# Two chained cross-attention layers: the first layer's product accumulated into the second layer's sums, q and k stacked by SBUF-to-SBUF transfers

### Which function is being tuned?

```python
# layer 0, per batch; CI = 128
g_x     = (g_w @ ctx + g_b).T
theta_x = (theta_w @ x + theta_b).T
phi_x   = phi_w @ ctx + phi_b
y  = ((theta_x @ phi_x / 512) @ g_x).T
wy = w_w @ y + w_b
x1 = bn_gamma * (wy - bn_mean) * rsqrt(bn_var + eps) + bn_beta + x
# layer 1; D = 32
q = (x1.T @ Wq.T) + bq
k = Wk @ ctx + bk
v = Wv @ ctx + bv
out = v @ softmax(q @ k, axis=2).T + x1
```

### What was edited?

- `x1` is no longer made. `wy` is written into the banks of the attended sums (`start` on its first product), `attend` adds to them, and `save_out` adds a second copy of x (`res_sb`, loaded from HBM again) and a combined shift.
- q is taken from x and from theta: Wq x, plus `t1_q`^T theta, where `t1_q` is 32 more columns of the `t1` product. Both are in float32 with four column tiles of 128 columns.
- k is projected the same way, from unsplit ctx and weights, instead of as a split product.
- The high and low parts of q and k are stacked by 12 SBUF-to-SBUF transfers each per batch, issued on the SP queue; `scores` multiplies 96 rows instead of 128.
- Projections run two batches ahead, v has three buffers, and the loop is unrolled in Python.

```diff
+            def stack_quarters(dst, parts, kinds, done):
+                for r, kind in enumerate(kinds):
+                    for g in range(GROUPS):
+                        sp.dma_start(dst[r * D:(r + 1) * D, g * P:(g + 1) * P].bitcast(F32),
+                                     parts[g * D:(g + 1) * D, kind, :].bitcast(F32)).then_inc(done, 16)
+            def stack_q(n):
+                sp.wait_ge(ql_saved, n + 1)
...
+                stack_quarters(q_st, q_parts, (0, 1, 0), q_stacked)
+            for b in SLOTS:
+                if exists(b + 1):
+                    stack_q(b + 1)
+                if exists(b + 2):
+                    stack_k(b + 2)
...
+                    load_x(b + 3)
...
+                    load_ctx(b + 4)
+                if exists(b):
+                    for c in range(CK):
+                        sp.wait_ge(out_saved, CK * b + c + 1)
+                        sp.dma_start(out_rows[b, c], out_sb[b % 2][:, c, :]).then_inc(stored[b % 2], 16)
+                    if exists(b + 2):
+                        load_res(b + 2)
...
-            def save_x1(a, c):
-                dve.wait_ge(wy_ready, count(a, CK, c + 1))
...
-                nc.vector.scalar_tensor_tensor(x1[a.parity][:, c, :], bank(a, f"wy{c}")[:], bn_shift[:, c:c + 1],
-                                               x_sb[a.parity][:, c, :], ALU.add, ALU.add).then_inc(x1_saved, 1)
...
+                nc.vector.scalar_tensor_tensor(out_sb[n % 2][:, c, :], pv_ps[c][:], out_shift[:, c:c + 1],
+                                               res_sb[n % 2][:, c, :], ALU.add, ALU.add).then_inc(out_saved, 1)
...
-                split_product(k_ps[:], [((wk_h[:, kk, :], wk_l[:, kk, :]), (ctx_h[p][:, kk, :], ctx_l[p][:, kk, :]))
-                                        for kk in range(CK)]).then_inc(k_ready, 1)
...
+                for kk in range(CK):
+                    for g in range(GROUPS):
+                        done = nc.tensor.matmul(k_ps[g * D:(g + 1) * D, 0:P], wk[:, kk, :],
+                                                ctx_sb[n % 2][:, kk, g * P:(g + 1) * P],
+                                                start=(kk == 0), stop=(kk == CK - 1), tile_position=(0, g * D))
+                done.then_inc(k_ready, 1)
...
-                nc.tensor.matmul(bank(a, "t1")[:, 0:C], mt[:], ww[:], start=True, stop=True).then_inc(t1_ready, 1)
+                nc.tensor.matmul(t1_ps[:, 0:T1], mt[:], ww[:], start=True, stop=True).then_inc(t1_ready, 1)
...
+            def project_q(n):
...
+                for kk in range(CK):
+                    for g in range(GROUPS):
+                        nc.tensor.matmul(q_ps[g * D:(g + 1) * D, 0:P], wq[:, kk, 0:D],
+                                         x_sb[n % 2][:, kk, g * P:(g + 1) * P],
+                                         start=(kk == 0), stop=False, tile_position=(0, g * D))
+                pe.wait_ge(thetal_saved, n + 1)
+                pe.wait_ge(t1l_saved, n + 1)
+                for part in (theta_h, theta_l):
+                    for g in range(GROUPS):
+                        done = nc.tensor.matmul(q_ps[g * D:(g + 1) * D, 0:P], t1_q[:],
+                                                part[n % 2][:, g * P:(g + 1) * P].bitcast(F32),
+                                                start=False, stop=(part is theta_l), tile_position=(0, g * D))
+                done.then_inc(q_ready, 1)
...
+            def scores(n):
+                pe.wait_ge(q_stacked, A_STACK * (n + 1))
+                pe.wait_ge(k_stacked[n % 2], A_STACK * (n // 2 + 1))
...
+                split_product(pv_ps[c][:], [((t1_h[p][:, cols], t1_l[p][:, cols]), (theta_h[p][:], theta_l[p][:]))], last=False)
...
+                elif exists(a):
...
+                        transpose_probs(b)
+                        product_wy(b, 0)
+                        product_wy(b, 1)
+                        project_pgv(a, 0)
+                    attend(b, 0)
+                    project_pgv(a, 1)
+                    scores(b + 1)
+                    attend(b, 1)
+                    project_pgv(a, 2)
+                    project_pgv(a, 3)
+                    project_theta(a, range(0, HALF))
+                    product_mt(a)
+                    project_theta(a, range(HALF, WHOLE))
+                    product_t1(a)
+                    if exists(a + 1):
+                        project_k(a + 1)
+                    project_q(a)
```

More of the change, by code:

```diff
@@ L17 @@
-from collections import namedtuple
 from contextlib import ExitStack
@@ L35 @@
 COLS = 15
[L38 to L51, removed]
 def xattn_kernel(nc, x, ctx, vectors, w_pgv, w_pack_a, w_pack_b, CI, D, out):
     B, C, N = x.shape
-    A_COLS, B_COLS = w_pack_a.shape[1], w_pack_b.shape[1]
-    CK, NT, REP = C // P, N // P, P // D
+    CK, NT, GROUPS = C // P, N // P, P // D
     PG = 2 * CI
-    assert CI == P and N == 512 and PG + C == 512 and REP == NT and B % 2 == 0
+    STACK = 3
+    T1 = C + D
+    assert CI == P and N == 512 and PG + C == 512 and GROUPS == NT
     x_rows = x.rearrange("b (k p) n -> b p k n", p=P)
@@ L79, in xattn_kernel, with pgv_ps, pt_ps @@
         ring_ps = [ps(f"ring_ps{r}") for r in range(2)]
[L80 to L90, removed]
+        k_ps, q_ps = pv_ps
+        theta_ps, mt_ps, t1_ps = ring_ps[0], ring_ps[1], ring_ps[1]
+        def pgv_ps(j):
+            return ring_ps[j % 2]
+        def pt_ps(i, n):
+            return [ring_ps[0], ring_ps[1], s_ps[0], s_ps[1]][i] if n == B - 1 else s_ps[i]
         vec = sb("vec", [P, COLS])
-        pack_a = sb("pack_a", [P, A_COLS])
-        pack_b = sb("pack_b", [P, B_COLS])
+        pack_a = sb("pack_a", [P, CK * D + CK * P + PG + P])
+        pack_b = sb("pack_b", [P, 2 * CK * CI])
         def views(pack, widths):
@@ L122, in xattn_kernel @@
         x_sb = [sb(f"x_sb{p}", [P, CK, N]) for p in range(2)]
+        res_sb = [sb(f"res_sb{p}", [P, CK, N]) for p in range(2)]
         ctx_sb = [sb(f"ctx_sb{p}", [P, CK, N]) for p in range(2)]
@@ L129, in xattn_kernel @@
         phig = sb("phig", [P, NT, PG])
-        theta_h = sb("theta_h", [P, N], F32R)
-        theta_l = sb("theta_l", [P, N], F32R)
+        theta_h = [sb(f"theta_h{p}", [P, N], F32R) for p in range(2)]
+        theta_l = [sb(f"theta_l{p}", [P, N], F32R) for p in range(2)]
         mt = sb("mt", [P, CI])
[L133 to L140, removed]
+        t1_h = [sb(f"t1_h{p}", [P, C], F32R) for p in range(2)]
+        t1_l = [sb(f"t1_l{p}", [P, C], F32R) for p in range(2)]
+        t1_q = sb("t1_q", [P, D])
+        v_h = [sb(f"v_h{p}", [P, NT, C], F32R) for p in range(3)]
+        v_l = [sb(f"v_l{p}", [P, NT, C], F32R) for p in range(3)]
+        k_parts = [sb(f"k_parts{p}", [P, 2, P], F32R) for p in range(2)]
+        q_parts = sb("q_parts", [P, 2, P], F32R)
         k_st = [sb(f"k_st{p}", [P, N], F32R) for p in range(2)]
@@ L174, in xattn_kernel @@
[L174 to L180, removed]
@@ L199, in is_at_most @@
[L199 to L208, removed]
+        vh_saved, thetah_saved, mt_saved, t1h_saved = sem("vh_saved"), sem("thetah_saved"), sem("mt_saved"), sem("t1h_saved")
+        kh_saved, qh_saved = sem("kh_saved"), sem("qh_saved")
@@ L240, in _ @@
-            run_slots(sp, slot)
+            load_ctx(1)
+            load_x(1)
+            load_res(0)
+            load_res(1)
+            for b in SLOTS:
[3 more added lines that the diff above has]
+                    stack_k(b + 2)
+                if exists(b + 1) and exists(b + 3):
+                    sp.wait_ge(q_ready, b + 2)
+                    sp.wait_ge(x_l_done, b + 2)
+                    load_x(b + 3)
+                if exists(b + 4):
+                    sp.wait_ge(k_ready, b + 3)
+                    sp.wait_ge(ctx_l_done, b + 3)
+                    if b + 2 == 0:
+                        sp.wait_ge(ctx_l_part_done, 1)
+                    load_ctx(b + 4)
[5 more added lines that the diff above has]
+                        load_res(b + 2)
@@ L261, in _ @@
                                     ALU.subtract).then_inc(ctx_l_part_done, 1)
[L263 to L270, removed]
-                    split_low(b.plus(2))
-                    split_x(b.plus(2))
@@ L274, in _, with save_v_high, save_theta_high @@
-            run_slots(pool, slot)
+            for b in SLOTS:
+                if exists(b + 2):
+                    split_x_low(b + 2)
+                if exists(b + 3):
+                    split_ctx_low(b + 3)
         @block.scalar
         def _(act):
+            def save_v_high(a, j):
+                act.wait_ge(pgv_ready, NT * a + j + 1)
+                nc.scalar.copy(v_h[a % 3][:, j, :], pgv_ps(j)[:, PG:]).then_inc(vh_saved, 1)
+            def save_theta_high(a):
+                act.wait_ge(theta_ready, a + 1)
+                nc.scalar.activation(theta_h[a % 2][:], theta_ps[:], ACT.Identity,
+                                     bias=vec[:, COL_THETA_B:COL_THETA_B + 1]).then_inc(thetah_saved, 1)
@@ L311, in save_pt_high @@
```

(215 more changed lines are left out.)

605 lines of the change are left out of this document (206 added, 399 removed).

### Where does the old version spend its time?

One profiled execution on the slowest core, in us unless ns is written; L12 is line 12 of the kernel. 1 busy time (PEld: TensorE's weight loads), 2 busy tenths in 40 slices (PEclk: granted clock), 3 DMA queues, 4 the chain that ended last, 5 costly groups with the idle time before them and its releaser, 6 DMA issues.

```text
span 359.1 us, 5429 instructions
## 1 busy us (share of the span) xinstructions
PE 343.1 (96%) x1847; PEld 267.4 (74%) x1847; DVE 264.8 (74%) x501; ACT 171.4 (48%) x388; POOL 77.7 (22%) x40
## 2 busy tenths in 40 slices
PE   7888999999999999999999999999999999999996
PEld 3667788786878868687786877868687886867764
DVE  5967778686876868588676877868688686867673
ACT  3247273461826438173562816447182652816351
POOL 3340503104050220504013050320505022050000
PEclk9999999999999999999999999999999999999999
DMA  7310040310404022040401304021040501300002
GB/s 282 139 60 1 29 149 0 118 59 29 148 3 173 0 74 101 29 146 0 159 16 45 130 29 146 0 98 77 29 146 0 175 0 63 112 29 29 2 29 89
DMA packets 14025, 26.45 MB, mean 74 GB/s; under 512 B 1216, under 2 KB 1216, under 8 KB 14016
## 3 DMA queue, kind: packets, MB, share of 16 engines
q1 hardware_dynamic: 13872, 26.32, 21.0%
q10 hardware_dynamic: 144, 0.01, 0.0%
HBM read 17.93 MB, written 8.39 MB: 73 GB/s over the span
## 4 chain that ended last, share of the span: by engine, by line
PE 77%; DVE 12%; issue 5%; ACT 4%; DMA 1%; DVEq 0%
PE ring_ps L665 31%; PE pv_ps L799 18%; PE s_ps L766 7%; PE pv_ps L665 6%; DVE x L522 5%; PE s_ps L739 5%; PE s_ps L760 4%; DVE x_h L413 4%; PE ring_ps L710 4%; PE ring_ps L719 2%; ACT t_h L327 1%; ACT probs L303 1%; PE s_ps L750 1%; DMA ctx_sb<-ctx_dram 1%; DVE ctx_l L457 0%
## 5 line engine op out<-in xcount | busy, mean ns | idle before, releaser
L250 POOL TENSOR_TENSOR ctx_l<-ctx_sb,ctx_h 128x1024 fp32r<-128x1024 f32 x15 | 36.0, 2397 | 226.2 <-DVE ctx_h L407 226.2
L303 ACT ACTIVATE probs<-s_ps,negmax 128x512 f32<-128x512 f32 x64 | 44.2, 697 | 27.0 <-DVE negmax L476 27.0
L799 PE MATMUL pv_ps<-pt_l,v_h 128*128 128x512 f32 x128 | 54.9, 429 | 0.1
L799 PE MATMUL pv_ps<-pt_h,v_h 128*128 128x512 f32 x128 | 52.1, 407 | 0.4 <-ACT pt_h L314 0.4
L799 PE MATMUL pv_ps<-pt_h,v_l 128*128 128x512 f32 x128 | 50.9, 397 | 0.0
L530 DVE SCALAR_TENSOR_TENSOR out_sb<-pv_ps,vec,x 128x512 f32<-128x512 f32 x32 | 23.8, 744 | 27.3 <-PE pv_ps L799 27.2
L665 PE MATMUL ring_ps<-pgv_wh,ctx_h 128*128 128x512 f32 x128 | 40.5, 397 | 2.0 <-DVE v_l L492 1.0
L491 DVE TENSOR_TENSOR phig<-ring_ps,pack_a 128x256 f32<-128x256 f32 x64 | 27.0, 421 | 20.9 <-ACT v_h L298 20.3
L332 ACT ACTIVATE q_parts<-s_ps,vec 128x256 fp32r<-128x256 f32 x16 | 7.6, 475 | 72.6 <-PE s_ps L739 72.6
L476 DVE TENSOR_REDUCE negmax<-s_ps 128x1 f32<-128x512 f32 x64 | 39.7, 681 | 1.2 <-PE s_ps L760 1.2
L665 PE MATMUL ring_ps<-pgv_wl,ctx_h 128*128 128x512 f32 x128 | 40.3, 395 | 0.3 <-DVE pgv_wl L460 0.3
(11 more groups left out here) (88 smaller groups left out, 564.8 us busy)
## 6 DMA issues: line engine op xcount, KB each, us to landing
ctx_sb<-ctx_dram SPq DMA_DIRECT2D x16, 512.0 KB, 3.9
x_sb<-x_dram SPq DMA_DIRECT2D x16, 512.0 KB, 4.6
out_dram<-out_sb SPq DMA_DIRECT2D x32, 256.0 KB, 2.0
pgv_raw<-w_pgv_dram SPq DMA_DIRECT2D x1, 512.0 KB, 4.6
pack_a<-w_pack_a_dram SPq DMA_DIRECT2D x1, 320.0 KB, 5.5
pack_b<-w_pack_b_dram SPq DMA_DIRECT2D x1, 288.0 KB, 6.7
vec<-vectors_dram ACTq DMA_DIRECT2D x1, 7.5 KB, 2.2
```

Of the source, the lines that this page charges most:

```text
L250: nc.gpsimd.tensor_tensor(ctx_l[b.parity][:], ctx_sb[b.parity][:], ctx_h[b.parity][:].bitcast(F32), ALU.subtract).then_inc(ctx_l_done, 1)
L303: nc.scalar.activation(probs[:, j, :], s_ps[j][:], ACT.Exp, bias=negmax[:, j:j + 1], accum_out=rowsum[:, j:j + 1]).then_inc(exp_done, 1)
L799: last = nc.tensor.matmul(pv_ps[c][:], v[p][:, i, c * P:(c + 1) * P], pt[:, i, :], start=(step == 0), stop=(step == 3 * NT - 1))
```

### How fast was the old version?

| quantity | before |
|---|---|
| time, median of 3 runs (range) | 361.76 us (361.62 to 361.82) |
| span of the profiled execution | 359.1 us |
| PE (TensorE matmul) busy | 343.1 us, 96% |
| PEld (weight load) busy | 267.4 us, 74% |
| DVE (VectorE) busy | 264.8 us, 74% |
| ACT (ScalarE) busy | 171.4 us, 48% |
| POOL (GpSimd) busy | 77.7 us, 22% |
| mean DMA rate over the span | 74 GB/s |
| granted TensorE clock, mean | 1.000 of full speed |

### Faster or slower?

The edit cost 11.0% of the run time.

| quantity | before | changed |
|---|---|---|
| time, median (range) | 361.69 us (361.61 to 361.82) | 401.51 us (399.64 to 402.41) |
| ratio to before, 95% interval | 1 | 1.1096 (1.1079 to 1.1113) |
| profiled execution: time; span | no time on record; 359.1 us | 401.13; 398.9 us |
| mean granted TensorE clock | 1.000 | 0.979 |

The kernel became 11% slower. These lines of the changed kernel's page answer to the table of before: busy time, clock in 40 slices, and the start of the chain that ended last.

A forecast was written before the change was run, and what follows sets the result against it. TensorE was taken to set the pace at 21.4 us per batch. A gross saving of 1.4 us less new waits left about 0.9 per batch, 14 over sixteen, less perhaps 1 for the prologue: 348 us, range 337 to 360.

The forecast's parts named there:

- the wait for q's stack: Between q's end and the scores: transfers take 9 us against 8.8 us of PE work, a stall of 0 to 0.4 us.
- The second: the prologue, given 1 us: Before the first attended sums, two batches are projected; this longer prologue gives back perhaps 1 us of the saving.
- 0.9 us per batch less TensorE work: PE's stream per batch: selection product 0.23 us and k 0.78 us saved, q 0.1 us more.
- the gap before q that disappears: PE's only steady gap, waiting for x1 before the q projection; it goes with x1, saving 0.52 us per batch.
- The terms that were priced: In each batch: selection product removed, 0.23 us; k from 1.38 to 0.6 us; q about 1.2 us, 0.1 more.
- The wait for the low parts of theta and `t1` ahead of q's second half: New wait in each batch, covered only by k and half of q, perhaps 0.4 us.
- The strongest way to end slower: Late stacking transfers: PE waits 1.2 us or more per batch before the scores, about 366 us; chance of slower 0.13.

### Why was the prediction wrong?

**The main cause.** The changed kernel is 39.8 us slower, and 27.8 us of that is the issuing of small transfers. q and k are stacked by 12 SBUF-to-SBUF transfers each per batch, and the SP queue issues them one after the other. With 4 transfers for each stack instead of 12 (the low parts left out of the scores) and nothing else changed in TensorE's stream, the kernel took 373.7 us instead of 401.5. With all transfers kept but four of q's twelve issued on ScalarE's queue, it took 386.1, and the wait for q was gone in every slot. So it is the time to issue, not the transfers or their bytes.

**The step that failed: the wait for q's stack.** The prediction put q's stack at some 9 us (6 us for 12 issues 0.5 us apart, about 1 us of eviction ahead of them, 2 us of landing behind) against 8.8 us of TensorE work, so a stall of 0 to 0.4 us. The form was right, and so were the 8.8 us: 8.9 in the slot that was followed. The issues were mis-sized. The 0.5 us were read from large loads from HBM, but a transfer of 32 partitions by 512 bytes between parts of SBUF took 0.59 us with 0.04 between, and now and then one took 1.16: 8.0 us on average for the twelve instead of 6. In the slot followed, eviction 0.8, issues 8.05 and landing 1.2 us after the last issue make 10.1 us; the landing, put 0.8 us too high, hid part of the error. TensorE then stood idle 1.2 us per steady slot on average, 18.9 us in all. When two times race that closely, 0.13 us per issue decides it. The Trainium skill (DMA: Bandwidth & Descriptors, section "Issuing engines are not separate DMA queues") says that issuing from several engines only saves the sequencer's time to start a DMA, "which is usually small relative to the DMA itself". The first half agrees with the run on two queues, whose landing stayed at 1.8 to 1.9 us. As to the second half, one issue took 0.59 us of the 1.8 us from its start to landing, but twelve in series took 8.0, and here the saved time was what counted.

**The second: the prologue, given 1 us.** It was counted as TensorE work moved forward. What happened is a convoy: the load of the third ctx stood behind k's twelve issues, VectorE waited 8.3 us for that load in front of the evictions of the second batch, and TensorE waited for those. Afterwards the granted clock was 0.51 of full speed between 38 and 41 us. The prediction never followed the SP queue through the first slots. Cutting only k's transfers brought this gap from 8.3 to 3.9 us. With both stacks cut, moving that one VectorE instruction behind the evictions took the gap away and gave 5.7 us (368.0 after 373.7). A further wait, 3.5 us in the first batch where there had been 1.0, stood in every run of the changed kernel and was not tested: VectorE took 2.44 us for an instruction of 0.42 while GpSimd was splitting the second ctx.

**The gain was there, but smaller.** Forecast was 0.9 us per batch less TensorE work, and 0.52 us for the gap before q that disappears. Without the late stacks a slot took 21.24 us with 0.59 + 0.37 us of gaps, so 20.28 us of work; before it was 21.37 - 0.52 = 20.85. The work shrank by 0.57 us. The terms that were priced came out nearly as forecast: read from start to start in one slot, k took 0.92 us less, the selection product's 0.23 were gone and q took 0.19 more, 0.96 in all. What was put at nothing took the rest: `t1` with its 288 columns took 0.32 us longer, theta in two pieces around `mt` 0.25 and smaller ones 0.4 together, while the attended sums, now in fewer pieces, took 0.54 less. With theta in one piece the work was no smaller (20.87 - 0.54 = 20.33), so cutting theta isn't the reason by itself.

**And new waits replaced the old one.** The wait for the low parts of theta and `t1` ahead of q's second half was seen, at 0.4 us, and was 0.59 us. The one in front of `mt`, 0.37 us, wasn't. Behind the last projection its rows go through a copy on ScalarE (0.38 us) and two instructions of VectorE (0.42 and 0.34), 1.2 us in all, and only the first half of theta covers them. Together the two are 0.96 us, more than the old gap of 0.52. With theta in one piece and k ahead of `t1`, the second wait went and the slot fell from 21.24 to 20.87 us, the time from 373.7 to 368.3; the first stayed at 0.54.

**The strongest way to end slower was named rightly and priced too low.** A stack late by 1.2 us per batch was put at 366 us, that is, with everything else as forecast. The lateness came out at just that, 1.19 us on average. With it and the smaller gain the 13 steady periods took 22.70 us on average (71.29 to 366.45 us), 1.33 above 21.37, which is 17 us; the other 22 or 23 of the 39.8 us lie in the first and last slots, for which the prediction had 1 us.

**What stays open.** With both stacks cut and the prologue's order mended, 368.0 - 361.5 = 6.5 us remain over the kernel before. The steady slot is then no slower (21.25 us against 21.37), so the rest is in the first and last slots: TensorE's waits outside the steady slots add up to 12.7 us in that kernel and to 5.2 before. The largest new ones are the 3.5 us in the first batch, 2.3 us before the last batch's product and 1.5 us before the first `wy`; no run took one of them away, so what each is worth isn't shown. The two changes of order were not run together either; by estimate that would be 368.0 - 13 * 0.37 = 363 us, still without the low parts and not below 361.5. Why some issues take twice the usual time is open too.

### What carries over to other kernels?

Count a chain of small transfers by issues times the issue time of that very kind of transfer, in series on its queue, and compare it with the work that must cover it; a race that is even within half a microsecond should be priced as lost. Compare it also with what it replaces: the product with a selection matrix had cost 0.23 us of TensorE, and the scores began 2.6 us after q's end (171.22 to 173.82), where the transfers took 10.1. Keeping that product in the changed kernel was not tried. A second queue for a part of the issues is a cheap help: it took 15.4 of the 39.8 us off. Follow every in-order queue through the first slots by itself: whatever waits there for a load or an eviction holds back all that is written behind it.

### What did the runs show of the hardware?

- Issuing one transfer took 0.59 us on SP for 32 partitions by 512 bytes from SBUF to SBUF, with 0.04 between, and single ones 1.16 us: 7.48 to 8.38 us for twelve. For 512 KB from HBM it took mostly 0.38 to 0.54 us; so the time doesn't follow the bytes. ScalarE issued four small ones in 2.47 us while SP issued eight in 4.94, 0.62 us each on both queues; in another slot the four took 3.71.
- From the start of its issue to its landing such a transfer took 1.8 us (median) on the SP queue alone, and 1.8 on SP and 1.9 on ScalarE's queue where both issued.
- VectorE took 2.44 us for a subtraction of 128x256 elements within SBUF while GpSimd did one of 128x1024, and 0.42 us for the same one while GpSimd was idle. No run separates the cause.
- The granted clock of TensorE fell from 2.4 to 1.2 GHz behind the idle 8.3 us in the prologue (0.51 of full speed between 38 and 41 us), behind the 3.8 us with shorter stacks (0.53 between 34 and 39), behind the 3.5 us before the last scores (0.57 between 378 and 383), behind the 3.5 us in the first batch (0.55 between 16.7 and 20.5), and behind the 2.8 us with two queues (0.59 between 57 and 61). Behind waits of 2.3 us near the end both levels were seen: 0.58 with q's stack alone cut, 1.00 with both. In the steady slots, with gaps of up to 1.6 us, it stayed at 1.00.
- A long gap thus costs its length and then, as some four pairs of products behind it come 0.85 us apart instead of 0.47, about 1.5 us more by estimate. The Trainium skill (TensorE: Matmul & The Clock Gate, section "What's actually happening") says that the clock is set by how busy TensorE has recently been. The falls above agree with this in kind.
